# Attention on one core: z's rounding and the copies of turned banks change places on ScalarE and VectorE

**Trace summary.** How to read it: one execution, slowest core, us unless ns; L and a number is a source line. 1 busy time by engine, 2 the same in 40 slices (tenths; PEclk the granted TensorE clock), 3 DMA queues, 4 the chain that set the end, 5 groups by cost and what they waited for, 6 DMA issues and landing times. The chain is left out here.

```text
span 1635.7 us, 24987 instructions
## 1 busy us (share of the span) xinstructions
PE 1359.8 (83%) x8579; PEld 1116.3 (68%) x8579; DVE 919.2 (56%) x2631; ACT 722.8 (44%) x1900; POOL 452.1 (28%) x568
## 2 busy tenths in 40 slices
PE   5889999999964099999999606889989899996785
PEld 4667777777754088899999605667777677774464
DVE  4777777777774001011101055777777777786877
ACT  4556566566641022222222204545555555554753
POOL 2633232232221600011121253522212212222442
PEclk9999999999985599999999857989999999998798
DMA  6520000000011234545554222000000000002000
GB/s 137 143 93 1 14 1 2 1 2 1 2 70 54 103 128 143 203 174 178 190 185 172 83 83 88 17 1 2 1 1 1 1 1 1 2 1 59 1 26 26
DMA packets 60660, 97.78 MB, mean 60 GB/s; under 512 B 27037, under 2 KB 50490, under 8 KB 54554
## 3 DMA queue, kind: packets, MB, share of 16 engines
q1 hardware_dynamic: 48634, 53.62, 10.7%
q0 software_dynamic: 8112, 41.91, 7.4%
q10 hardware_dynamic: 3792, 0.67, 0.3%
HBM read 83.86 MB, written 19.45 MB: 63 GB/s over the span
## 5 line engine op out<-in xcount | busy, mean ns | idle before, releaser
L647 POOL TENSOR_TENSOR att_probs<-att_probs,att_rsum 128x384 f32<-128x384 f32 x320 | 215.8, 700 | 653.2 <-DVE att_rsum L874 653.2
L732 ACT ACTIVATE att_probs<-att_s,att_negmax 128x256 f32<-128x256 f32 (+3 forms) x512 | 263.6, 527 | 147.9 <-DVE att_negmax L869 147.4
L1407 ACT ACTIVATE ex_a<-ex_h,g_small 128x256 f32<-128x256 f32 x184 | 87.3, 474 | 324.4 <-PE ex_h L1478 324.4
L1426 DVE TENSOR_SCALAR ex_t<-ex_t,g_small 128x256 f32<-128x256 f32 x46 | 22.9, 539 | 349.6 <-DMA g_small<-small_rows,g_owner 202.6
L1069 PE MATMUL att_ring<-ident,att_probs 128*128 128x128 f32 x1280 | 182.7, 283 | 36.9 <-DVE att_pT L893 24.9
L1478 PE MATMUL ex_h<-ex_t,g_w 128*128 128x256 f32 x736 | 209.1, 408 | 1.1 <-DVE ex_t L1426 1.1
L1069 PEld LDWEIGHTS att_ring<-ident,att_probs 128*128 128x128 f32 x1280 | 137.9, 142 | 84.7 <-DVE att_pT L893 32.7
L1478 PEld LDWEIGHTS ex_h<-ex_t,g_w 128*128 128x128 f32 x736 | 190.5, 331 | 6.4 <-DVE ex_t L1426 1.5
L1491 PE MATMUL ex_y<-g_w,ex_a 128*128 128x256 f32 x736 | 188.5, 379 | 0.0
L744 ACT ACTIVATE att_pT<-att_ring 128x512 f32<-128x512 f32 (+1 forms) x192 | 100.1, 556 | 132.4 <-PE att_ring L1069 132.4
L1086 PE MATMUL att_z<-att_pT,att_v 128*64 128x256 f32 (+1 forms) x1536 | 154.3, 350 | 0.0
(11 more groups left out here) (292 smaller groups left out, 2694.8 us busy)
## 6 DMA issues: line engine op xcount, KB each, us to landing
g_w<-in_L_ffn_fc_w SPq DMA_DIRECT2D x16, 1024.0 KB, 5.3
ex_rows<-sent_rows SPq DMA_DIRECT2D x23, 256.0 KB, 2.9
made_rows<-ex_y SPq DMA_DIRECT2D x23, 256.0 KB, 2.1
x_sb<-in_x SPq DMA_DIRECT2D x4, 512.0 KB, 6.0
out<-x_sb SPq DMA_DIRECT2D x4, 512.0 KB, 2.9
sent_rows<-in_x SPq DMA_DIRECT2D x1, 1792.0 KB, 22.4
c_rows<-in_ctx SPq DMA_DIRECT2D x3, 512.0 KB, 5.3
g_small<-small_rows SPq DMA_DIRECT2D x8, 134.0 KB, 5.3
```

Source lines behind the costliest of these rows:

```text
L647: pool.tensor_tensor(prob_tile(j, h), prob_tile(j, h), rsum[:, j, h:h + 1].to_broadcast([P, width[j]]), ALU.mult).then_inc(pool_norm_ready, 1)
L732: act.activation(prob_tile(j, h), s_ps[i % 2][:, h, 0:width[j]], ACT.Exp, bias=negmax[:, j, h:h + 1], accum_out=sums[:, j, h:h + 1], scale ...
L1407: act.activation(a_sb[:, n % RING, :], h_ps[n % 4][:, 0:BLOCK], ACT.Gelu_apprx_tanh, bias=g.b1(j, s)).then_inc(a_ready, 1)
```

**Starting point.**

| what | value |
|---|---|
| median of three runs | 1637.39 us (1635.62 to 1637.81) |
| the profiled execution: its own time, its span | 1637.59 us, 1635.7 us |
| TensorE matmul, busy | 1359.8 us (83%) |
| VectorE, busy | 919.2 us (56%) |
| ScalarE, busy | 722.8 us (44%) |
| GpSimd, busy | 452.1 us (28%) |
| from 40 to 320 us (causal): matmul, VectorE, ScalarE | 261.39, 214.80, 165.63 us of 280 |
| from 1000 to 1400 us (mostly banded): the same | 360.43, 298.12, 212.68 us of 400 |

**Task.**

```python
q, k, v = heads(norm(x) @ W_Q + b_Q), heads(ctx @ W_K + b_K), heads(ctx @ W_V + b_V)
scores = einsum('bqhe,bkhe->bhqk', q, k) / 8          # 64 ** 0.5
pattern = softmax(where(mask, scores, -1e5))            # second layer: -inf
z = einsum('bkhe,bhqk->bqhe', v, pattern)
x = x + einsum('bqhe,hed->bqd', z, W_O) + b_O           # second layer: no biases
```

**Modification.** On ScalarE the first of the wide turns that it copies now stands ahead of rounding z, the second behind it. On VectorE all its wide turns (two in the causal attention, one in the banded) stand ahead of z's low half. Nothing else is altered.

```diff
@@ ScalarE
                     exp_of(n, 2)
                     exp_of(n, 3)
+                    early = [q for q in t_of[0] + t_of[1] if q in act_turns]
+                    turn_of(n, early[0])
                     if n >= 1:
                         z_of(n - 1)
-                    for q in t_of[0] + t_of[1]:
+                    for q in early[1:]:
                         turn_of(n, q)
@@ VectorE
                     if TPB - 1 in dve_norms:
                         norm_of(n, TPB - 1)
+                    for q in t_of[0] + t_of[1]:
+                        turn_of(n, q)
                     if n >= 1:
                         z_of(n - 1)
-                    for q in t_of[0] + t_of[1]:
-                        turn_of(n, q)
```

**Outcome.** The kernel needs nearly the same time, 0.42% less.

The change made the kernel faster: 1629.7 us median (1625.62 to 1632.93, six runs) against 1637.1 us (1635.48 to 1638.04), a ratio of 0.9958, 95% interval 0.9942 to 0.9974, or about 7 us. The profiled execution took 1629.43 us with a span of 1627.5 us, 8.2 us shorter than before.

A forecast was written before the change was run, and what follows sets the result against it. It took TensorE's own stream to bound the causal stage and VectorE to run without a pause in the banded one. A gain of 5 us less 2 us gave 1634.5 us, range 1628 to 1640.5.

The forecast's parts named there:

- The fourth turn starts 0.1 to 0.25 us earlier in all 32 units, 3 to 8 us: Causal attention: ScalarE's earlier copy of the first bank starts the fourth turn sooner, removing 3 to 8 us over 32.
- Up to 0.25 us later maxima cost 2 us, in about eight units where VectorE's copies already hold TensorE: Causal attention: VectorE does z behind its copies, next masked maximum about 0.25 us later, costing some 2 us.
- The banded stage counts for nothing, its wait reappears at the output projection: Banded attention: the 0.41 us wait before the transposes goes but reappears at the output projection; nothing counted.
- 5 less 2, 1634.5 us: Whole kernel: 5 us gained less 2 us lost, both in the causal attention, giving 1634.5 us.

**Why the prediction was right in its direction and wrong in where the gain came from.**

**The cause.** A turn is one PSUM bank of transposed probabilities; TensorE fills a ring of three banks and needs the first one copied before it can make the fourth turn. The change gains because, in 13 of the 32 causal units, ScalarE came to the rounding of z well after the turns had begun, so that TensorE, with all three banks full, stood 0.56 us in eleven of them, and 0.96 and 0.98 us in two without a projection of V, until ScalarE had copied the first. With the copy ahead of z the wait went in the eleven and fell to 0.40 and 0.38 us in the two: 7.3 us of waits. One more, at the start of the stage, fell from 1.43 to 0.86 us, which makes 7.9 us.

Against that, in the seven places of the causal stage where TensorE already waited for VectorE's copies, that wait grew by 0.47 to 0.58 us, 3.6 us in all; in four of the seven it took back most or all of what the same unit had gained (in one, the wait ahead of the projection of q rose from 0.17 to 0.67 us). Gains and losses leave some 4.3 us. Five of the thirteen units became 0.56 to 0.61 us shorter.

With the change made only in the 15 causal units that have a bank of transposed context or input ahead of their last scores, or no V, the kernel took 1629.78 us, ratio 0.9960 (0.9940 to 0.9979), which holds the whole change's 0.9958; made in the other 17 alone, 1638.43 us, ratio 1.0008 (0.9994 to 1.0021). Counted in the same way, these waits give a net gain of 5.8 us for the 15 and a net loss of 1.5 us for the 17. A fit of time against the mean granted clock over 116 executions gives a gain of 4.8 us (+-1.4) and a loss of 1.7 us (+-1.1) at equal clock.

**Why ScalarE is late there.** VectorE's order has the low half of that bank of transposed input or context ahead of the last two maxima, and ScalarE's exponentials wait for these: 1.54 us in such a unit, 0.87 us in one of 12.8 us. Without V it is the low half of K: in such a unit VectorE rounds it from 440.89 to 441.63 us, the last two maxima follow at once, and ScalarE waits 1.90 us for them. The waits are measured; that this rounding is their cause is read from the order of the program and wasn't tried by itself.

**"The fourth turn starts 0.1 to 0.25 us earlier in all 32 units, 3 to 8 us": the step that failed.** It divided 5.0 us of waiting by some 20 units. The row of waits had said nine times, 0.6 us at the longest; it was 0.56 us in nine units and nothing in the others. In the eleven units of 12.8 us TensorE's matmuls stand without a gap (12.80 us busy of 12.80) and the change gave +0.01 us. The unit whose timeline was read was one of these: it showed the mechanism, 0.1 us of an earlier copy, and not the gain. That the 7.9 us of waits that went lie within 3 to 8 us is luck in part, since they were not where the forecast put them.

**"Up to 0.25 us later maxima cost 2 us, in about eight units where VectorE's copies already hold TensorE": right in kind and in number, too small in size.** VectorE's copy of the two banks now waits for TensorE (0.80 us in the unit shown) where z's low half used to fill the gap. Most units absorb it, as predicted. In seven places TensorE's wait for VectorE grew, by about 0.5 us and not 0.25 us: 3.6 us instead of 2. Of these units the three that stand behind VectorE's work on a batch's means and variances gained nothing to set against it and became 0.35 us longer, and the unit behind one of them 0.16 us.

**"The banded stage counts for nothing, its wait reappears at the output projection": right.** 0.41 and 0.20 us became 0 and 0.80 us, and the ordinary units kept 13.6 us. Changed alone, that stage gave a ratio of 0.9991 (0.9978 to 1.0003). The profiled execution of the whole change did have a banded stage 4.5 us shorter, by units with an output projection at the higher clock; a kernel whose banded stage was that of before showed two of these units at the same lengths (15.54 and 15.21 us against 15.54 and 15.23 us). So the 4.5 us aren't shown to be the change's. Whether it alters the chance of a fall of the clock stays open; by the interval's end the banded part can be worth 3.6 us at most.

**"5 less 2, 1634.5 us" against 1629.7 us.** The direction was right, and both terms were too small: 7.9 us of waits went and 3.6 us came, so that the net, 4.3 us against 3, was off by less than either. At equal clock the change in the causal attention alone was worth 4.1 us (+-1.1). The whole change was worth 5.6 us (+-1.5), or 4.2 us (+-1.6) without one execution that lies far off the line. The rest of the 7 us between the medians isn't told from what the clock did.

**The halves need each other, which the prediction didn't say.** ScalarE's half alone made the kernel slower, 1644.46 us, ratio 1.0048: z's low half still stood first on VectorE, which waited 1.53 us for the high half with two full banks behind it. VectorE's half alone also did, 1641.0 us, ratio 1.0030: TensorE's waits for ScalarE from 60 to 320 us stayed (5.6 us in ten, 5.0 us in nine before), and VectorE waited for the late turn as well (0.75 us in one unit). The page "TensorE: Matmul & The Clock Gate" of the Trainium skill (Part 1, "Architectural detail: the array is 16× 32×32, not 1× 128×128") calls the queues of ScalarE and VectorE strictly first in, first out. The trace of ScalarE's half alone agrees: VectorE's copies stood behind an operation that was not ready for 1.53 us.

**What to carry to other kernels.**

Before a mean wait is multiplied by the number of rounds, look at how many waits it is made of and in which rounds: here nine of some 20 units had it all, 0.56 us each, and the unit that was read had none. When two engines share a producer and a consumer in fixed orders, move the pair together: each order is right only beside the other's, and either half alone lost 0.3 to 0.5%. What a trace shows as a gain in a stage should be held against a trace in which that stage is untouched: here the 4.5 us of the banded stage did not stand that.

**What the runs showed of the hardware.**

One banded unit, with the same instructions, took 16.48 us at a mean granted clock of 0.90 in the execution of before and 15.54 us at 1.00 in that of the kernel with only the late causal units changed: full clock is 2.4 GHz, the lower level 1.2 GHz. In both its output projection followed a wait of 2.13 us for VectorE. So the fall isn't set by the unit's own instructions alone. The same page of the Trainium skill (Part 1, "What's actually happening") says that the window in which activity is watched runs freely and doesn't start with the kernel, which fits this. Over 116 executions 0.001 of mean clock went with 0.86 us, and such differences account for 60% of the variance of the times within a kernel (with the change in the causal attention alone, from 1627.44 us at a clock of 0.920 to 1636.76 us at 0.913), so a change of a few us needs several executions.
